# Attention inside a three-stage kernel: inverse levels as small products read from a gram of quadrants, gate products in column halves, and a new order of the work

**Trace summary.** How to read it: one execution, slowest core, us unless ns; L and a number is a source line. 1 busy time by engine, 2 the same in 40 slices (tenths; PEclk the granted TensorE clock), 3 DMA queues, 4 the chain that set the end, 5 groups by cost and what they waited for, 6 DMA issues and landing times. The chain is left out here.

```text
span 1665.0 us, 38930 instructions
## 1 busy us (share of the span) xinstructions
PE 1347.3 (81%) x12840; PEld 1216.8 (73%) x12840; DVE 1083.1 (65%) x2722; ACT 952.1 (57%) x1948; POOL 967.9 (58%) x1716
## 2 busy tenths in 40 slices
PE   6774886688368999999999998999997618885885
PEld 6674785678357888888888787887886518875875
DVE  6664554345367878879889797887985445552553
ACT  2214552555146877878778686786865226544552
POOL 4662555255435766677776777767766324552555
PEclk6556998899778999999999999999998659996998
DMA  6427863764101212232323223122231456646651
GB/s 204 152 103 197 257 201 128 262 212 146 53 16 36 50 51 45 49 86 61 82 51 83 68 56 91 49 73 66 61 78 50 147 165 230 216 148 235 202 194 58
DMA packets 224034, 196.04 MB, mean 118 GB/s; under 512 B 105556, under 2 KB 186714, under 8 KB 223840
## 3 DMA queue, kind: packets, MB, share of 16 engines
q1 hardware_dynamic: 190560, 117.21, 25.6%
q0 software_dynamic: 24576, 67.94, 11.1%
q10 hardware_dynamic: 8704, 8.39, 1.7%
HBM read 103.68 MB, written 96.10 MB: 120 GB/s over the span
## 5 line engine op out<-in xcount | busy, mean ns | idle before, releaser
L1552 DVE SCALAR_TENSOR_TENSOR raw_w<-attn_raw,taps,raw_w 128x256 f32<-128x256 f32 x576 | 255.8, 507 | 30.3 <-ACT raw_w L1934 30.2
L468 PE MATMUL ffn_both<-ws,ffn_xhi 128*128 x1152 | 209.5, 295 | 3.0 <-issue 0.9
L457 PE MATMUL ffn_both<-ident,ffn_xb 128*128 128x128 f32 x576 | 86.2, 293 | 115.5 <-ACT ffn_xb L753 95.7
L468 PEld LDWEIGHTS ffn_both<-ws,ffn_xhi 128*128 128x128 f32 x1152 | 169.8, 197 | 9.9 <-issue 9.5
L457 PEld LDWEIGHTS ffn_both<-ident,ffn_xb 128*128 128x128 f32 x576 | 69.6, 150 | 123.2 <-ACT ffn_xb L753 79.7
L491 PE MATMUL ffn_yb<-ws,ffn_hhi 128*128 x576 | 131.2, 309 | 32.1 <-issue 16.1
L2219 POOL TENSOR_TENSOR attn_inv<-attn_inv,attn_term 64x14 f32<-64x14 f32 (+6 forms) x448 | 133.4, 298 | 35.1
L2216 POOL TENSOR_TENSOR attn_term<-attn_small,attn_inv 64x14 f32<-64x14 f32 (+6 forms) x448 | 125.1, 279 | 32.6
L1204 PE MATMUL attn_fr<-attn_xhi,wqkv 128*128 128x256 f32 x768 | 139.8, 292 | 3.7 <-ACT attn_bth L1941 2.1
L491 PEld LDWEIGHTS ffn_yb<-ws,ffn_hhi 128*128 128x128 f32 x576 | 102.2, 206 | 40.8 <-issue 40.6
L662 DVE TENSOR_TENSOR ffn_hid<-ffn_both,ffn_sil 128x512 f32<-128x512 f32 x72 | 49.6, 689 | 115.5 <-ACT ffn_sil L765 81.8
(11 more groups left out here) (310 smaller groups left out, 3932.1 us busy)
## 6 DMA issues: line engine op xcount, KB each, us to landing
ffn_more_rows<-second_rows SPq DMA_DIRECT2D x56, 259.0 KB
ffn_xb<-second_rows SPq DMA_DIRECT2D x48, 259.0 KB
raw_w<-second_rows SPq DMA_DIRECT2D x40, 259.0 KB
ffn_more_rows<-first_rows SPq DMA_DIRECT2D x64, 131.0 KB
ffn_xb<-in_L_attn_x_dram SPq DMA_DIRECT2D x8, 1024.0 KB, 6.4
attn_xin<-x_after_first ACTq DMA_DIRECT2D x32, 256.0 KB, 2.9
attn_xres<-x_after_first SPq DMA_DIRECT2D x32, 256.0 KB, 3.0
x_after_attention<-attn_xres SPq DMA_DIRECT2D x32, 256.0 KB, 2.2
```

Of the source, the lines that this page charges most:

```text
L457: last = pe.transpose(tr[:, q, j * P:(j + 1) * P], xs[:, k % 2, j, q * P:(q + 1) * P], ident[:])
L468: last = pe.matmul(hp[:, j, :], (xhi, xlo)[b][:, k % 2, q, j * P:(j + 1) * P], ws[:, bass.ds(experts[j], 1), a, q].rearrange("p o d -> p ( ...
L1552: dve.scalar_tensor_tensor(acc[:, j, r], raw[:, j, r, :, tap:tap + P], taps[:, j, r, tap:tap + 1], acc[:, j, r], ALU.mult, ALU.add)\
```

**Timings so far.**

| quantity | before |
|---|---|
| time, median of 3 runs | 1678.02 us (1674.5 to 1678.43) |
| the profiled execution: time / span | 1666.8 us / 1665.0 us |
| TensorE matmul busy in the span | 1347.3 us (81%) |
| VectorE busy | 1083.1 us (65%) |
| ScalarE busy | 952.1 us (57%) |
| GpSimd busy | 967.9 us (58%) |
| mean granted TensorE clock | 0.884 |

**Reference program.**

```python
# D = 64, C = 64 (chunk), H = 4 heads, L = 4096, B = 2
def step(S, ch):
    Q, K, V, bt = ch
    Kb = K * bt
    Vb = V * bt
    A = jnp.eye(C) + jnp.tril(jnp.einsum('bhcd,bhed->bhce', Kb, K), -1)
    T = solve_triangular(A, I32, lower=True)
    W = T @ Kb
    U = T @ Vb
    St = S.swapaxes(-1, -2)
    mid = U - W @ St
    O = Q @ St + jnp.einsum('bhcd,bhed->bhce', Q, K) * M @ mid
    S_new = S + mid.swapaxes(-1, -2) @ K
    return (S_new, O)
...
x = x + 0.5 * ffn(layernorm(x), ...)
x = x + attention(layernorm(x), ...)
x = x + 0.5 * ffn(layernorm(x), ...)
# gate inside ffn: softmax(x @ gate_w), the two best of E = 8 experts
```

**Patch.** The gram is computed in 64 by 64 quadrants, with only the quadrants that are needed, and laid out so that the small blocks of two heads lie side by side. The products of the levels 16 and 32 read these blocks where they lie, in tiles of 32 or 64 rows and columns, in place of copies side by side; ScalarE instead makes two masked copies of the small inverses (`odd_rows`). Masks and intermediate results have half the columns. The pieces that are spread through DRAM are 32 elements long, where they were 16. The gate product is computed in two halves of 64 columns. The indirect stores of rows are 3, 2, 3 and 0 in the four steps, where they were 3, 1, 2 and 2. The order of the work is new on every engine.

```diff
 # TensorE
 def gram(g, q):
-                        last = pe.matmul(tp[:, h, s * 2 * P:(s + 1) * 2 * P], kq[a, par, q, s, 0, :],
-                                         kq[a, par, q, s], start=(s == 0), stop=True, skip_group_check=True)
+                        for c in range(2):
+                            b = slice(64 * c, 64 * (c + 1))
+                            pe.matmul(tp[b, h, P * s + 64 * c:P * (s + 1)], kq[a, par, q, s, 1, b], kq[a, par, q, s, 0, 64 * c:],
+                                      start=(s == 0), stop=True, skip_group_check=True)
+                    for h in range(2):
+                        a = slice(h * D, (h + 1) * D)
+                        for c in range(2):
+                            b = slice(64 * c, 64 * (c + 1))
+                            out = tp[b, h, 2 * P:].rearrange("p (x s t) -> p x s t", x=2, s=2)[:, 1 - c:, s]
+                            keys = kq[a, par, q, s, 1].rearrange("p (x t) -> p x t", x=2)[:, 0:1 + c]
+                            last = pe.matmul(out, kq[a, par, q, s, 1, b], keys,
+                                             start=False, stop=True, skip_group_check=True)
 def first_products16(t):
-                pe.wait_ge(r16_ready, R16 * (m + 1))
-                pe.wait_ge(n16_ready, 4 * (m + 1))
-                for i in range(4):
-                    last = pe.matmul(tp[:, 0, i * P:(i + 1) * P], n16[:, i], r16[:].rearrange("p g c -> p (g c)"),
-                                     start=(i == 0), stop=True, skip_group_check=True)
+                pe.wait_ge(odd16_ready, 2 * (m + 1))
+                for i in range(2):
+                    for r in range(PR):
+                        for s in range(2):
+                            g = 2 * SB * (2 * r + s)
+                            for b in range(2):
+                                a = slice(64 * b, 64 * (b + 1))
+                                last = pe.matmul(tp[g:g + 2 * SB, b, 64 * i:64 * (i + 1)],
+                                                 near[a, par % 2, r, s, 2 * i].rearrange("p h t -> p (h t)"), odd16[a, i, r],
+                                                 start=(i == 0), stop=True, skip_group_check=True)
 ... (second_products16, the product of first_products32, second_products32: each 4 calls of 128x128, now 8 of 64 columns)
 def gate_products(u, v):
-                        last = pe.matmul(sc[:, 1, s * E:(s + 1) * E], gT[:, q, s * P:(s + 1) * P], gws[:, q, :],
-                                         start=(s == 0 and q == 0), stop=(q == KC - 1), skip_group_check=True)
+                        for c in range(2):
+                            a = s * P + c * 64
+                            last = pe.matmul(sc[64 * c:64 * (c + 1), 1, s * E:(s + 1) * E], gT[:, q, a:a + 64], gws[:, q, :],
+                                             start=(s == 0 and q == 0), stop=(q == KC - 1), skip_group_check=True)
 # ScalarE
-            def side_by_side(t):
-                ... (4 copies of 32x128 and 2 of 32x256 a step)
+            def odd_rows(t):
+                m = t[0]
+                act.wait_ge(r16_ready, R16 * (m + 1))
+                wait(act, x16_done, m)
+                for i in range(2):
+                    act.activation(odd16[:, i].rearrange("p r c -> p (r c)"), r16[:].rearrange("p r s c -> p (r s c)"),
+                                   ACT.Copy, scale=odd_even[:, 4 + i:5 + i])\
+                        .then_inc(odd16_ready, 1)
 # SyncE, spread_blocks
-                    sp.dma_start(n_dram[b].rearrange("g r c -> r g c"),
-                                 nn[a, par % 2].rearrange("p s h t -> p (s h) t")[:, :, a]).then_inc(blocks_out, 16)
+                    sp.dma_start(n_dram[:, b].rearrange("r (i h) c -> r i (h c)", h=2),
+                                 near[a, par % 2, :, :, b % 4].rearrange("p r s h t -> p (r s) (h t)")).then_inc(blocks_out, 16)
 # VectorE, order of the body (cut)
-                if s:
-                    out_norm(s)
                 if t:
                     first_out16(t)
+                if s:
+                    out_norm(s)
...
 # TensorE, order of the body (cut)
-                if s:
-                    state_in(s, v)
                 if g:
                     gram(g, 0)
+                if s:
+                    state_in(s, v)
...
                     outputs(s)
-                    state_out(s)
                 if t:
                     first_products16(t)
...
                 if t:
                     second_products16(t)
+                if s:
+                    state_out(s)
+                if t:
+                    first_products32(t)
                 if f:
                     qkv(f, 2)
...
+                if t:
+                    first_products64(t)
+                if s:
+                    out_project(s)
                 if t:
                     second_products64(t)
 # GpSimd, order of the body (cut)
                 if v and v[1] == 0:
-                    gate_scatter(v, 2, 5)
+                    gate_scatter(v, 0, 1)
...
+                if v and v[1] == 0:
+                    gate_scatter(v, 1, 2)
+                    gate_scatter(v, 2, 3)
                 if v and v[1] == 1 and (v[0] > 0):
-                    gate_scatter((v[0] - 1, 1), 5, 6)
+                    gate_scatter((v[0] - 1, 1), 3, 4)
+                    gate_scatter((v[0] - 1, 1), 4, 5)
                 if v and v[1] == 2 and (v[0] > 0):
-                    gate_scatter((v[0] - 1, 2), 6, GB)
+                    gate_scatter((v[0] - 1, 2), 5, 6)
+                    gate_scatter((v[0] - 1, 2), 6, 7)
                 if s:
                     out_factor(s)
                 if g:
                     invert_blocks(g, 1, SB // 2 - 2)
                     invert_blocks(g, SB // 2 - 2, SB - 1)
-                if v and v[1] == 3:
-                    gate_scatter(v, 0, GB if isinstance(v[0], int) and v[0] == NS // 4 - 1 else 2)
                 if f:
                     key_norms(f)
+                if v and v[1] == 2 and (v[0] > 0):
+                    gate_scatter((v[0] - 1, 2), 7, 8)
...
                     values(f)
```

More of the change, by code:

```diff
@@ L945, in attention @@
         inv = sb("inv", [BP, 2, SB, SB])
[L950 to L957, removed]
+        r16 = sb("r16", [P, PR, 2, 2 * SB])
+        odd16 = sb("odd16", [P, 2, PR, 4 * SB])
+        i16 = sb("i16", [P, 4, 4 * SB])
+        x16 = sb("x16", [P, 2, 2, 4 * SB])
+        r32 = sb("r32", [P, PR, 2, 2, 2 * SB])
+        i32 = sb("i32", [P, 2, 2, 4 * SB])
+        x32 = sb("x32", [P, 2, 2, 4 * SB])
         tt = sb("tt", [P, H, P // 2])
-        tb = sb("tb", [P, 2, H, P])
-        inverses = (raw_w[:, 4608:5632].rearrange("p (s h t) -> p s h t", s=2, h=H), tb[:])
+        tb = sb("tb", [P, PR, 2, 2, P])
+        inverses = (raw_w[:, 4608:5632].rearrange("p (r s h t) -> p r s h t", r=PR, s=2, h=2), tb[:])
         state = sb("state", [P, 2, PR, P])
@@ L964, in attention @@
         mid = mid_room[:, 0].rearrange("p h t -> p (h t)").rearrange("p (s h d) -> p s h d", s=2, h=H)
-        past, skipped = (t[:].rearrange("p s h t -> p (s h t)")[:, 0:NTL * (E - 1)]
-                         .rearrange("p (r t e) -> p r t e", r=2, e=E - 1) for t in (tb, mid_room))
+        past, skipped = (t[:, 0:NTL * (E - 1)].rearrange("p (r t e) -> p r t e", r=2, e=E - 1) for t in (
+            tb[:].rearrange("p r s h t -> p (r s h t)"), mid_room[:].rearrange("p s h t -> p (s h t)")))
         oms = sb("oms", [P, 2, H])
@@ L1141, in take_blocks @@
                 hold(solve_step, SOLVE * m)
-                sp.dma_start(small[:], n_dram.rearrange("b g r c -> (b g) r c")).then_inc(blocks_in, 16)
+                sp.dma_start(small[:], n_dram.rearrange("r b g c -> (b g) r c")).then_inc(blocks_in, 16)
             def collect_inverses(g):
@@ L1172, in body @@
                 if s:
+                    load_residual(s)
                     store_result(s)
+                if s and isinstance(s[0], int) and (s[0] == NS - 1):
+                    load_weights()
                 if g:
@@ L1280, in second_products16 @@
                 pe.wait_ge(x16_ready, m + 1)
-                for i in range(4):
-                    last = pe.matmul(tp[:, 1, 0:P], i16[:, i], x16[:, i], start=(i == 0), stop=(i == 3),
-                                     skip_group_check=True)
+                pe.wait_ge(r16_ready, R16 * (m + 1))
+                for i in range(2):
+                    for r in range(PR):
+                        a = slice(64 * r, 64 * (r + 1))
+                        for b in range(2):
+                            c = P * b + 32 * i
+                            last = pe.matmul(tp[64 * b:64 * (b + 1), r].rearrange("p (s c) -> p s c", s=2)[:, :, P:P + 2 * SB],
+                                             i16[a].rearrange("p i t -> p (i t)")[:, c:c + 64], x16[a, b, i],
+                                             start=(i == 0), stop=(i == 1), skip_group_check=True)
                 last.then_inc(u16_done, 1)
```

(150 more changed lines are left out.)

136 lines of the change are left out of this document (65 added, 71 removed).

**Effect.** Change in run time: +0.42%.

The kernel after the change takes 1681.93 us against 1675.24 us before (medians of 28 runs each): ratio 1.0042, 95% interval 1.0024 to 1.0059. It is slower by about 0.4%. The profiled executions took 1681.98 us (span 1679.8) and 1666.8 us; they are single executions, 15 us apart where the medians differ by 7, so the traces are read for where time goes and the ratios for how much.

What follows compares the result with a forecast made beforehand. It took the SyncE dependence loop and VectorE (344 of 400 us) as limits after the change; about 1.3 us off the spread, 42 us over 32 steps, turns 1678 into 1636 us, range 1602 to 1672.

Steps and rivals of the forecast that it cites:

- The bound: Attention's steady steps: TensorE, busy 381 of 400 us, shares the limit with the 26.62 us SyncE loop; afterwards loop and VectorE limit.
- TensorE's gain would turn into waiting: Attention steps: beyond the 42 us from the shorter spread, the rest of what TensorE gains becomes waiting.
- The round that the forecast read: SyncE's dependence loop in attention: 26.62 us from spread to spread, with no wait in it that another engine ends.
- about 1.3 us off the spread: Spread of small blocks through DRAM: pieces twice as long, half as many; about 1.3 us less a step, 42 over 32.
- TensorE's term: Attention's inverse products, gate product and grams on TensorE: narrower calls take some 2 to 3.5 us less a step.
- The slow side that was named: VectorE's output sums behind the first inverse product join two loops, costing 1.8 us a step: about 1694 us; slower 0.13.

**Why the prediction was wrong.**

It forecast 1636 us; the kernel took 1682, 0.4% slower than before.

**The main cause.** The period of the attention is set by a round trip on the SyncE queue: spread the small blocks to DRAM, take them from there into another layout, solve on GpSimd, collect the inverses in DRAM, place them for TensorE. A part of the change that the prediction did not price made one station of it longer. The blocks now lie in DRAM by rows, and the take reads 1,024 pieces of 64 bytes in place of 64 pieces of 1 KB. From its issue to the solve the median rose from 2.23 to 2.87 us. Done alone in the kernel before, this layout cost 0.75% (0.47 to 1.02%, some 12.6 us); with long pieces in the take (and other rows in the blocks), the kernel after stands at 0.997 (0.9945 to 0.9994) of before in place of 1.0042. So the take costs about 12 us, the whole rest of the change gains about 5 (1 to 9), and the sum is the loss of 7. Against the forecast gain of 42 us that is a miss of 49: 42 for a gain that did not come, 12 for the take, less the 5.

**What held.** The bound was named rightly: the forecast said that TensorE, busy for 381 of 400 us, shared the limit with this round trip, and that TensorE's gain would turn into waiting. TensorE's busy time fell to 348 us in 400, and its idle time rose from 19 to 52 us. VectorE's wait for the first product of the placed inverses rose from 1.5 to 36.4 us, but the new order chose that place: with the output sums put back in front of the product it was 2.1 us, at the same period. With half of the solve left out, the kernel before gained 1.7% although TensorE had as much to do, which shows that the round trip was a limit there already. The round that the forecast read, 26.62 us, was a long one; the mean is 25.15.

**The step that failed: about 1.3 us off the spread, 42 us over 32 steps.** The argument was that its pieces are twice as long and half as many; the size was an estimate that no row shows. The time from the spread's start to the take was 6.09 us before and 6.05 us after: the term is nought. The eight transfers took 431 ns of issue each before and 427 ns after, so their price goes by transfers and not by pieces at this size; and the last has to land before the take can be issued. The Trainium skill says of a DMA that many descriptors can be emitted before their cost shows ("DMA: Bandwidth & Descriptors", section "Anatomy of one DMA — SWDGE (gpsimd) path", written of GpSimd's path while this queue is SyncE's). The spread's 1,024 and 512 pieces agree with that. The take does not: as one transfer, with 1,024 pieces in place of 64, it came 0.64 us later to the solve.

**What the sum left out.** The write side of the layout was looked at and its read side was not. One layout of the blocks serves both. Long pieces on one side were bought with short ones on the other: 448 packets more a step in sum.

**TensorE's term was at or below the low end of its range, and the time did not follow it.** Forecast were 2 to 3.5 us less a step. The products did shrink, and the first one more than thought: it was to give less than the 0.52 us of the others, and its sixteen calls took 0.46 us where four wide ones took 1.16:

```profile
816.80 0.46 PE L1288 MATMUL attn_tp<-attn_odd,raw_w 64*32 64x64 f32 x32
```

But busy time for each step fell only from 24.0 to 22.2 us (381.44 and 347.64 us in 400, times the periods of 25.15 and 25.60 us). A part was taken back by the granted clock, 0.99 before and 0.95 after in this window: the projections, which the change leaves alone, took 286 ns for each record before and 300 after:

```profile
L1204 PE MATMUL attn_fr<-attn_xhi,wqkv 128*128 128x256 f32 x384 | 68.0, 286 | 0.0
```
```profile
L1204 PE MATMUL attn_fr<-attn_xhi,wqkv 128*128 128x256 f32 x378 | 71.4, 300 | 0.0
```

With long pieces in the take the clock was 0.98 and the busy time 21.8 us a step, 2.2 less than before.

**The slow side that was named was not the one that came.** It was that VectorE's output sums, now behind the first inverse product, would join two loops and cost 1.8 us a step. With the sums put back in front the kernel stood at 1.0081 (1.0056 to 1.0107) of before, no faster than with the change. GpSimd's wait for the sums does rise with the change, from 23.0 to 43.2 us in 400, but most of it lies where GpSimd would wait for the blocks in any case: the time from the take to the solve is 3.19 us on the mean with the new order and 3.15 with the old one.

**Open.** With half of the solve left out the kernel after came to 1642 us, and not to 1620 or less as expected. There the store of the step's rows, ahead in the same queue, held the collect for 1.95 us a step on the mean. How much TensorE's smaller products are worth with the round trip out of the way altogether was not measured.

**What to carry to other kernels.**

Where a value goes from one engine through DRAM and back in every step, follow that round trip station by station before pricing any engine's work: the engine that is 95% busy may only share the limit with it. When a layout in DRAM changes, count the pieces of every transfer that touches it, the reads with the writes. Work taken from an engine beside such a loop comes back as a wait. Where an engine waits depends on the order of its work, so the stations of the loop say what a change costs, and the place of the longest wait does not: here it could be moved without a change of the period.

**What the runs showed of the hardware.**

Eight transfers of 8 KB each, SBUF to DRAM, cost the same in 512 pieces of 128 bytes as in 1,024 of 64 bytes (427 and 431 ns of issue each, 6.05 and 6.09 us up to the next transfer, which needs them all). One transfer of 64 KB, DRAM to SBUF, did feel its pieces: 1,024 of 64 bytes in place of 64 of 1 KB took 623 ns of issue in place of 492, and 0.64 us more until the data could be used. The number of the pieces, their length and their places in DRAM changed together, so which of them costs the time is not shown.
